# In-degree factor folded into the message, masks written to PSUM, eight row buffers for the first gathers, small columns stored in pieces

### What is the reference?

```python
def _graph_conv(x, src, dst, out_norm_src, in_norm_dst, W, b):
    xn = x * out_norm_src[:, None]
    msg = xn[src]
    agg = jax.ops.segment_sum(msg, dst, num_segments=N_NODES)
    agg = agg * in_norm_dst[:, None]
    return agg @ W + b
h = jax.nn.relu(_graph_conv(x, edge_src, edge_dst, src_norm, dst_norm, W1, b1))
h = jax.nn.relu(_graph_conv(h, edge_src, edge_dst, src_norm, dst_norm, W2, b2))
...
x = _layernorm(x + h)
# three _transformer_conv layers follow (q[dst], k[src], v[src], softmax over the edges of a node),
# and a second residual with a layer norm
```

### What does the change do?

1. The first gathers write into eight chunk buffers in two groups of four (existing tiles that are idle then), in place of two. SyncE copies four parts of x to `ext`, waits for a group, stores its four chunks; semaphores count groups.
2. The small columns are stored by SyncE in 16 pieces, four behind each of groups 7 to 10, in place of two stores from ScalarE's queue.
3. The in-degree norm multiplies the message in place of the sum: `inn` is now one array (both directions joined, one square root and one reciprocal). In the first round the small product norm x in-degree replaces a small copy; in the second it is made once for all edges. `rows_in` on VectorE becomes `rows_packed`, a ScalarE copy, and `extract` moves to ScalarE; GpSimd waits for `extract` too in the first round.
4. In the two rounds the mask goes to one PSUM bank, which the scan reads, in place of two SBUF buffers; the turned rows share the bank of the turned `t1`.
5. The order of the calls in a step changes on PE, ACT and DVE.

```diff
+AUX_FROM, AUX_PARTS, GROUP = 7, 16, 4
...
+        first_rows = [gt[0], gt[1], flat(xin[0]), flat(xin[1]), x1b[0][:, 0:HC], x1b[1][:, 0:HC], flat(hrow[0]), flat(hrow[1])]
...
-        trz, trd = bank(0), [bank(k) for k in (3, 2, 3)]
+        trz, trd = bank(2), [bank(k) for k in (3, 2, 3)]
+        mask_p = bank(0)
...
-            def xd_body(i):
-                for b in range(2):
-                    c = 2 * i + b
-                    part = bass.ds(c * (NPAD // CH), NPAD // CH)
+            aux_rows = ext.rearrange("(p c) f -> p c f", p=P)
+            for g in range(CH // GROUP):
+                chunks_of = range(g * GROUP, (g + 1) * GROUP)
+                for c in chunks_of:
+                    part = slice(c * (NPAD // CH), (c + 1) * (NPAD // CH))
                     sp.dma_start(ext[part, 0:D], x[part, :]).then_inc(S["ext_stored"], 16)
-                    need(sp, ld["got"][b], 16 * T * (i + 1))
-                    sp.dma_start(rows(xd_rows)[:, bass.ds(c * HC, HC)], x1b[b][:, 0:HC]).then_inc(ld["st_xd"][b], 16)
-            pairs(sp, PAIRS, xd_body)
+                sp.wait_ge(ld["got"][g % 2], 16 * T * GROUP * (g // 2 + 1))
+                for c in chunks_of:
+                    sp.dma_start(rows(xd_rows)[:, c * HC:(c + 1) * HC], first_rows[c % (2 * GROUP)]).then_inc(ld["st_xd"][g % 2], 16)
+                if g == AUX_FROM:
+                    sp.wait_ge(S["aux_done"], 1)
+                for k in range((g - AUX_FROM) * GROUP, (g - AUX_FROM + 1) * GROUP):
+                    if 0 <= k < AUX_PARTS:
+                        cols = slice(k * NN // AUX_PARTS, (k + 1) * NN // AUX_PARTS)
+                        sp.dma_start(aux_rows[:, cols, D:XW], aux[:, cols, :]).then_inc(S["ext_stored"], 16)
...
             for c in range(CH):
-                need(pool, ld["st_xd"][c % 2], 16 * (c // 2))
-                gathers(0, c, stage_i[1], x, NPAD - 1, lambda b, t: x1b[b][:, t * D:(t + 1) * D], D)
-            pool.wait_ge(S["ext_stored"], 16 * (CH + 2))
+                g = c // GROUP
+                if c % GROUP == 0:
+                    need(pool, ld["st_xd"][g % 2], 16 * GROUP * (g // 2))
+                gathers(ld["got"][g % 2], c, stage_i[1], x, lambda t: first_rows[c % (2 * GROUP)][:, t * D:(t + 1) * D], D)
+            pool.wait_ge(ld["st_xd"][0], LB)
+            pool.wait_ge(S["ext_stored"], 16 * (CH + AUX_PARTS))
...
                     need(pool, S["gc_msg"], r * CH + c - 1)
-                    gathers(1 + r, c, idx, table, bound, lambda b, t: gs[b][:, t, :], width)
+                    if r == 0:
+                        need(pool, S["gc_extract"], c - 1)
+                    gathers(ld["gat"][c % 2], c, idx, table, lambda t: gs[c % 2][:, t, :], width)
...
-            act.wait_ge(S["aux_done"], 1)
-            for k in range(2):
-                cols = slice(k * EC, (k + 1) * EC)
-                act.dma_start(ext.rearrange("(p c) f -> p c f", p=P)[:, cols, D:XW], aux[:, cols, :]).then_inc(S["ext_stored"], 16)
...
             def gc_mask(s):
-                need(act, S["gc_agg"], s.n - 2)
-                fill_mask(s.c, s.b, int(REVERSE[s.r]), S["gc_maskF"])
+                need(act, S["gc_agg"], s.n - 1)
+                fill_mask(s.c, mask_p, int(REVERSE[s.r]), S["gc_maskF"])
+            def rows_packed(s):
+                act.wait_ge(S["gc_agg"], s.n)
+                need(act, S["gc_zT"], s.n - 1)
+                act.copy(u1[:, :, :], fj(aggF[s.b])).then_inc(S["gc_z"], 1)
+            def extract(s):
+                cols = bass.ds(s.c * T, T)
+                act.wait_ge(ld["gat"][s.b], 16 * T * (s.h + 1))
+                act.copy(idx_f[:, :, cols], gs[s.b][:, :, D + 1:XW].rearrange("p t k -> p k t"))
+                act.copy(norm_e[:, cols], gs[s.b][:, :, D]).then_inc(S["gc_extract"], 1)
...
             def message(s):
                 v.wait_ge(ld["gat"][s.b], 16 * T * (s.h + 1))
+                factor = per_edge[:, bass.ds(s.c * T, T)]
                 if s.r == 0:
-                    extract(s)
-                norm = gs[s.b][:, :, D] if s.r == 0 else norm_r[:, bass.ds(s.c * T, T)]
-                v.tensor_copy(norm_p, norm).then_inc(S["gc_norm"], 1)
-                v.wait_ge(S["gc_norm"], s.n)
-                v.tensor_tensor(fj(msgF), gs[s.b][:, :, 0:D], bc(norm_p, D), ALU.mult).then_inc(S["gc_msg"], 1)
+                    v.tensor_tensor(norm_p, gs[s.b][:, :, D], factor, ALU.mult).then_inc(S["gc_norm"], 1)
+                    v.wait_ge(S["gc_norm"], s.n)
+                    factor = norm_p
+                v.tensor_tensor(fj(msgF), gs[s.b][:, :, 0:D], bc(factor, D), ALU.mult).then_inc(S["gc_msg"], 1)
...
-                v.tensor_tensor_scan(aggF[s.b][:, :], maskF[s.b][:, :], msgF[:, :], 0.0, ALU.mult, ALU.add
+                v.tensor_tensor_scan(aggF[s.b][:, :], mask_p, msgF[:, :], 0.0, ALU.mult, ALU.add
                                      ).then_inc(S["gc_agg"], 1)
-            def rows_in(s):
-                v.wait_ge(S["gc_agg"], s.n)
-                need(v, S["gc_zT"], s.n - 1)
-                v.tensor_tensor(u1[:, :, :], fj(aggF[s.b]), bc(per_edge[:, bass.ds(s.c * T, T)], D), ALU.mult
-                                ).then_inc(S["gc_z"], 1)
...
-            order(v.tensor_copy(per_edge, inn[1][:, :]))
+            order(v.tensor_tensor(per_edge, norm_e[:, ::-1], inn[:, ::-1], ALU.mult))
```

More of the change, by code:

```diff
@@ L198, in gnn_kernel @@
         fixed = [sb(f"fixed_{d}", [P, 2]) for d in range(2)]
-        inn = [sb(f"inn_{d}", [P, EC]) for d in range(2)]
+        inn = sb("inn", [P, EC])
         fixi = [sb(f"fixi_{d}", [P, 4], I32) for d in range(2)]
@@ L202, in gnn_kernel @@
         norm_e = sb("norm_e", [P, EC])
-        norm_r = sb("norm_r", [P, EC])
         idx_f = sb("idx_f", [P, 3, EC])
@@ L240, in gnn_kernel @@
         gs = [sb(f"gs{b}", [P, T, XW]) for b in range(2)]
+        flat = lambda t: t[:, :, :].rearrange("p t f -> p (t f)")
         gt = [g[:, :, :].rearrange("p t f -> p (t f)")[:, 0:HC] for g in gs]
@@ L326, in quads @@
             pairs(eng, QUADS, body)
-        flat = lambda t: t[:, :, :].rearrange("p t f -> p (t f)")
         def fj(t):
@@ L386, in _ @@
             sp.dma_start(slope[:, 0:1], prelu_a.unsqueeze(0).broadcast_to([P, 1])).then_inc(S["w_loaded"], 16)
-            def xd_body(i):
-                for b in range(2):
-                    c = 2 * i + b
-                    part = bass.ds(c * (NPAD // CH), NPAD // CH)
-                    sp.dma_start(ext[part, 0:D], x[part, :]).then_inc(S["ext_stored"], 16)
-                    need(sp, ld["got"][b], 16 * T * (i + 1))
-                    sp.dma_start(rows(xd_rows)[:, bass.ds(c * HC, HC)], x1b[b][:, 0:HC]).then_inc(ld["st_xd"][b], 16)
-            pairs(sp, PAIRS, xd_body)
+            aux_rows = ext.rearrange("(p c) f -> p c f", p=P)
[3 more added lines that the diff above has]
+                    part = slice(c * (NPAD // CH), (c + 1) * (NPAD // CH))
+                    sp.dma_start(ext[part, 0:D], x[part, :]).then_inc(S["ext_stored"], 16)
+                sp.wait_ge(ld["got"][g % 2], 16 * T * GROUP * (g // 2 + 1))
[7 more added lines that the diff above has]
+                        sp.dma_start(aux_rows[:, cols, D:XW], aux[:, cols, :]).then_inc(S["ext_stored"], 16)
             xr = rows(x, 0, NPAD)
-            for b in range(2):
-                sp.wait_ge(ld["st_xd"][b], LB)
+            sp.wait_ge(ld["st_xd"][0], LB)
             def gc_loads(s):
@@ L475, in _ @@
                     opened(r)
+                    sp.wait_ge(ld["st_xd"][1], LB)
                 for b in range(2):
@@ L587, in _, with gathers @@
             pool.memset(eps_t[:, :], EPS).then_inc(S["pool_consts"], 1)
-            def gathers(phase, c, idx, table, bound, to, width):
+            def gathers(done, c, idx, table, to, width):
                 for t in range(T):
-                    pool.indirect_dma_start(out=to(c % 2, t)[:, 0:width], out_offset=None, in_=table,
+                    pool.indirect_dma_start(out=to(t)[:, 0:width], out_offset=None, in_=table,
                                             in_offset=bass.IndirectOffsetOnAxis(ap=idx[:, c * T + t:c * T + t + 1], axis=0),
-                                            ).then_inc(ld["got" if phase == 0 else "gat"][c % 2], 16)
+                                            ).then_inc(done, 16)
             def opened(r):
@@ L646, in _ @@
                 idx = stage_i[0] if r == 0 else gi[GI[r]]
-                table, bound, width = (ext, NPAD - 1, XW) if r == 0 else (tab_h1, EPAD + P - 1, D)
+                table, width = (ext, XW) if r == 0 else (tab_h1, D)
                 if r == 0:
@@ L674, in _ @@
                     need(pool, S["t_trg"], l * CH + c - 1)
-                    gathers(1 + r, c, idx, tab[l], NPAD + EPAD - 1, lambda b, t: gt[b][:, t * D:(t + 1) * D], D)
+                    gathers(ld["gat"][c % 2], c, idx, tab[l], lambda t: gt[c % 2][:, t * D:(t + 1) * D], D)
                     if l == 2 and c >= 2:
```

(108 more changed lines are left out.)

### What did one profiled run look like?

The page is one execution under the profiler, slowest core; times in us unless marked ns, Lnnn a source line. Parts: engine busy times, 40 slices in busy tenths (PEclk is TensorE's granted clock), DMA queues, the critical chain, the costliest instruction groups (busy, mean ns, idle before and its releaser), DMA issues.

```text
span 4155.2 us, 68614 instructions
## 1 busy us (share of the span) xinstructions
PE 2575.4 (62%) x14011; PEld 2130.8 (51%) x14011; DVE 3029.5 (73%) x7354; ACT 2192.8 (53%) x7136; POOL 2964.9 (71%) x2791
## 2 busy tenths in 40 slices
PE   7994003888867888867677747777644444444442
PEld 2331002777756777756666646767634443434342
DVE  8999023999979999968888778888855555555554
ACT  6883002777758888854444424444434444444443
POOL 8886467777757667637777747777657777777775
PEclk9997555999988888867666656666655555555555
DMA  4448995666656666634444424444422223232221
GB/s 82 79 79 68 73 92 125 211 206 211 199 162 200 196 200 196 199 125 137 129 128 139 129 87 137 138 130 134 120 82 77 84 75 86 75 86 75 80 81 41
DMA packets 528060, 514.52 MB, mean 124 GB/s; under 512 B 276930, under 2 KB 419057, under 8 KB 527986
## 3 DMA queue, kind: packets, MB, share of 16 engines
q1 hardware_dynamic: 338738, 422.65, 33.3%
q0 software_dynamic: 88720, 89.48, 11.6%
q10 hardware_dynamic: 100528, 1.64, 4.2%
HBM read 218.37 MB, written 324.76 MB: 131 GB/s over the span
## 4 chain that ended last, share of the span: by engine, by line
POOL 36%; issue 20%; DVE 10%; PE 3%; DMA 1%; ACT 1%; DVEq 0%; POOLq 0%; SPq 0%; ACTq 0%
POOL gs L592 28%; POOL out L669 9%; DVE ps L1152 1%; DVE degrees_or_dense L1156 1%; PE ps L776 1%; PE ps L768 1%; DVE aux_or_rows L1549 1%; DVE aggF L1543 1%; DVE aux_or_rows L1177 1%; DVE ps L1173 1%; DVE degrees_or_dense L1475 1%; DVE nodes_or_dense L1468 1%; PE ps L760 0%; DMA gs<-tab,gi 0%; PE ps L773 0%
## 5 line engine op out<-in xcount | busy, mean ns | idle before, releaser
L592 POOL DMA_INDIRECT gs<-tab,gi x1176 | 1274.1, 1083 | 387.5 <-issue 372.6
L768 PE MATMUL ps<-ident,gs 128*128 128x128 f32 (+1 forms) x672 | 164.0, 392 | 847.2 <-DMA gs<-tab,gi 847.1
L592 POOL DMA_INDIRECT x1b<-in_x,stage_i x392 | 456.9, 1166 | 199.4 <-issue 129.3
L776 PEld LDWEIGHTS ps<-wpair,degrees_or_dense 128*128 128x128 f32 (+1 forms) x3584 | 552.8, 206 | 65.9 <-issue 9.6
L776 PE MATMUL ps<-wpair,degrees_or_dense 128*128 128x128 f32 (+1 forms) x3584 | 578.6, 296 | 0.0
L768 PEld LDWEIGHTS ps<-ident,gs 128*128 128x128 f32 (+1 forms) x672 | 103.1, 188 | 896.6 <-issue 895.2
L903 ACT ACTIVATE degrees_or_dense<-degrees_or_dense 128x64 f32<-128x64 f32 x1568 | 377.0, 244 | 300.1 <-DVE degrees_or_dense L1798 193.7
L592 POOL DMA_INDIRECT gs<-tab_h,gi x392 | 411.2, 1049 | 172.0 <-issue 113.4
L669 POOL DMA_INDIRECT out<-aux_or_rows,gi x392 | 412.8, 1053 | 132.1 <-issue 118.5
L760 PE MATMUL ps<-wkv,kvin 97*128 97x128 f32 x2352 | 495.3, 396 | 0.9 <-ACT kvin L1089 0.8
L760 PE MATMUL ps<-wqs,hdT 65*128 65x128 f32 x2352 | 484.1, 389 | 12.6 <-ACT hdT L1094 12.4
(11 more groups left out here) (291 smaller groups left out, 5909.8 us busy)
## 6 DMA issues: line engine op xcount, KB each, us to landing
tab<-nodes_or_dense SPq DMA_DIRECT2D x336, 224.0 KB, 2.3
agg_blk<-aggF SPq DMA_DIRECT2D x280, 256.0 KB
hd_blk<-hd SPq DMA_DIRECT2D x168, 256.0 KB
tab<-aux_or_rows SPq DMA_DIRECT2D x168, 224.0 KB
hrow<-tab SPq DMA_DIRECT2D x168, 224.0 KB
ext<-in_x SPq DMA_DIRECT2D x56, 448.0 KB
xin<-in_x SPq DMA_DIRECT2D x112, 224.0 KB
out<-ehots_or_sums_and_output SPq DMA_DIRECT2D x112, 224.0 KB
```

The costliest lines, as they stand in the source:

```text
L592: pool.indirect_dma_start(out=to(c % 2, t)[:, 0:width], out_offset=None, in_=table, in_offset=bass.IndirectOffsetOnAxis(ap=idx[:, c * T + ...
L768: m = pe.transpose(to[0:w * D, t // 2 * P:(t // 2 + 1) * P], tiles(t, w), ident[:, :])
L776: m = pe.matmul(to[:, t * D:t * D + w], lhs[0:w, t // 2 * P:(t // 2 + 1) * P], wpair[k][0:w, 0:w], start=False, stop=t + 2 >= T, skip_grou ...
```

### How long did it take before?

| what | us |
|---|---|
| median of 3 runs | 4161.87 (4158.72 to 4166.26) |
| profiled execution: its own time, its span | 4157.34, 4155.2 |

### Faster or slower?

The kernel now needs 2.7% less time.

| | us |
|---|---|
| before, median of 4 | 4160.3 (4158.51 to 4166.26) |
| changed, median of 4 | 4051.32 (4038.11 to 4052.96) |
| ratio | 0.9729, 95% interval 0.9706 to 0.9752 |
| profiled execution of the changed kernel: its own time, its span | 4038.11, 4036.4 |

A forecast was written before the change was run, and what follows sets the result against it. GpSimd's first gathers bound the start, GpSimd's issue the first round and VectorE the second. Gains of 60 + 8 + 45 + 2 = 115 us gave 4047 us, range 4000 to 4105 us.

The forecast's parts named there:

- First gathers: Ahead of the first round: eight row buffers let GpSimd run on, small columns in SyncE's queue; 60 us off the start.
- First round: GpSimd waits only for issue, 508 of 518 us; only gathers stretched beside a busy VectorE can shrink; 8 us less.
- Second round: VectorE, busy 195.71 of 200 us, loses a product and a copy, some 60 us over 56 steps; 45 us taken.
- step of 10.8 us: Second round before the change: a step takes 10.8 us, of which ScalarE is busy 8.7 us.
- Fix-ups: Between the rounds: the fix-ups give 2 us.
- A slower end: ScalarE sets the step in both rounds, about 10.7 and 11.7 us, costing 130 us: about 4230 us; slower 0.05.

### Why the prediction came out right, and where its terms missed

The forecast was 4047 us, from 4162, and 4051.32 was measured. It took 60 us from the first gathers, 8 from the first round, 45 from the second and 2 from the fix-ups. The two profiles have 41.6, 9.8, 47.1 and 13.7. That the sum is this close is luck: the first gathers gave 18 us less than forecast, and the fix-ups 12 more.

The main cause of the gain: GpSimd's first gathers wait less for stored row buffers (37 us less; the first round starts 42 earlier, and with the eight row buffers and the stored pieces alone the kernel took 0.9898 of the time before), and VectorE's step in the second round is shorter by the in-degree product and a small copy (47 us). VectorE is busy 10.17 us of a 10.36 us step before the change and 9.21 of 9.52 after it. The rest are 10 us in the first round, whose gathers the scan no longer stretches, and 14 us at the two fix-ups.

- **First gathers, 60 forecast, 41.6 measured: the term that was mis-sized.** The mechanism was right: GpSimd waited 70.1 us for row buffers before, 32.7 after. The forecast paced SyncE's queue by the small columns alone, 46 us a group, and left out the copies of x that stand in the same queue between them. A group of four pieces, four copies and four stored buffers took 50.7 to 51.8 us, and GpSimd's two long waits left were 16.7 and 14.8 us. With the copies issued ahead of the small columns the first round started at 608.2 us, 40 or more earlier than in the other kernels with eight buffers on the same chip (648.3 to 653.0), and the ratio to before went from 0.9729 to 0.9631.
- **First round, 8 forecast, 9.8 measured.** GpSimd sets the pace there, as the forecast had it, and only its gathers shrank: from 382.3 to 370.0 us, while GpSimd now waits 4.9 us for the extraction that moved to ScalarE. With the masks put back in SBUF and all else as changed, the round took 517.2 us instead of 497.4, and the mean gather 986 ns instead of 944. What the forecast missed is the cause: not a less busy VectorE, but a scan that reads one operand from PSUM.
- **Second round, 45 forecast, 47.1 measured.** VectorE's busy time fell by 0.96 us a step, 54 us over 56 steps; 47 arrived, as VectorE was idle 3% of the step instead of 2%. That the gathers got shorter by 41 us in all had no part in it: with the masks in SBUF, which gave 26 of these back, this round took 530.3 us instead of 533.2. The forecast's step of 10.8 us before the change was read too long: by the gathers it is 10.36 (580.3 / 56), so ScalarE's 161.32 of 200 us are 8.4 us a step and not 8.7.
- **Fix-ups, 2 forecast, 13.7 measured.** Five small VectorE operations in each became one, from 1200.54 to 1202.45 us before in the first, 1.9 us, about what the forecast took for all fix-ups. The rest lies around them: GpSimd's wait for the stored sums fell from 12.24 to 9.18 and from 17.91 to 15.39 us, and that for the finished row from 12.66 to 9.24 and from 20.89 to 16.21. Which operation gave how much wasn't tried.
- **A slower end was near, but not by the way that was named.** The forecast had ScalarE, which takes on the packing and fills the one mask bank, set the step at 10.7 and 11.7 us. In the changed kernel ScalarE is busy 7.8 and 8.9 us a step, 93% in the second round, and VectorE, at 97%, sets that step. But with the product moved to the message and the masks, the first gathers and the order of calls left as before, a step took 743.2 / 56 = 13.3 us in the first round and 12.9 in the second, and the kernel 1.0845 of the time before. There ScalarE was busy 59% of the first round: PE waited some 1.7 us a step for the packing, its granted clock was 0.60, and PE set the step. With the masks in PSUM alone, in the old order, the kernel took 1.0369 of the time before. With the new order, the masks in PSUM and the extraction on ScalarE, but the product put back on VectorE, it took 1.0063, though it kept the earlier start of the first round. So the move didn't pay in the old order, nor the new order without the move: the gain in the second round took both. The forecast priced neither the order nor PE's clock, and nothing in it says why a slower end should have a chance of 0.05 only.

What stays open: which call of the new order matters most, as no kernel had the new order alone. The place where the product went back into VectorE's list was chosen by hand, and the packing and the extraction got places of their own in the old order; others might cost less. Open too is why PE's clock stayed low for so long with the product moved.

### What carries over to other kernels?

Price a freed buffer by the whole queue that empties it, with every transfer that stands between two stores, and not by the slowest kind alone. Work moved off the busiest engine pays only when the engine that takes it can do it before its consumer is due: look at what PE will wait for. In the two kernels here in which PE waited for ScalarE in nearly every step of the first round, its clock was 0.60 and 0.70, and both lost time. Where GpSimd issues indirect DMAs as the pacemaker, look at which VectorE operations read two operands from SBUF beside them.

### What did the runs show of the hardware?

A scan with both operands in SBUF holds up a gather that GpSimd starts during it until 0.75 us after its own end (1.75 us instead of 0.94 in one pair), and one that reads its mask from PSUM doesn't: the mean gather of a round took 943 to 944 ns in all kernels with the mask in PSUM, 968 to 1050 in those without. A gather that started ahead of the scan kept to 0.94 to 0.99 us. The Trainium skill says in "SBUF — State Buffer", section "SBUF: two separate sides", that VectorE and GpSimd share a pair of ports by an exclusive lock, held for the whole instruction, and that a VectorE operation with two SBUF inputs takes it against a GpSimd operation that reads SBUF; these traces agree, with the numbers above.

Most of what the moved product cost in the old order came with PE's lower clock. PE waited about 1.7 us a step for ScalarE there; its granted clock was 0.60 on average over 570 us, where the changed kernel had 0.96 from 650 to 1120. Eight products took 2.10 us at the 1.2 GHz level and 1.19 at 2.4, and a step 15.0 and 9.7. The clock fell at such waits: four transposes took 0.63 us behind the wait that ended at 935.00 us, and 1.09 behind the next, which ended at 944.64. But it didn't fall at each: three waits as long, up to 935.00, left it at 2.4 GHz (916 to 944 us). Nor does the size of the wait alone explain the 0.60: before the change PE waited as much for VectorE in the second round (76.5 us in 46 waits, from 1260 to 1800 us), and its clock was 0.86 on average. The traces show one difference. With the product moved PE waited 1.6 us in each step at the lower level too (748 to 778 us); before the change it had no wait in its stretch at the lower level from 1434 to 1450 us, and the upper level came back. No run tests whether that is the reason.

Copies of x between HBM tables took SyncE 9.15 us for four ahead of the small columns and 18.8 to 20.7 us behind four pieces of them in the same queue.
